# Attention tails, first bf16 queries and the slot bias: a later turn, another engine and a row of phi

## The chip, the cores and the metric

One core of a Trainium2 chip. The metric is the device time of one execution in microseconds (us). Engines: TensorE (PE; its weight loads are PEld), VectorE (DVE), ScalarE (ACT), GpSimd (POOL), and SyncE (SP), which issues most DMAs. The granted clock (PEclk) is what TensorE was given, 1.00 being full speed.

## What is computed

Four layers over x (16 x 128 tokens x 256), each a gated cross-attention to a context of the same shape and a gated mixture of experts:

```python
x = x + tanh(g_xattn[n]) * attention_n(layernorm(x), ctx, ...)
x = x + tanh(g_ffn[n]) * mixture_n(layernorm(x), ...)
...
# attention 0 to 2 (16 heads of 16); attention 1 adds a bias and a mask
scores = einsum("bhqd,bhkd->bhqk", Q, K) / sqrt(16)
out = einsum("bhqk,bhkd->bhqd", softmax(scores), V) @ Wo + bo
...
# mixture 2 (Soft): 64 experts of 32 slots = 2048 slots
logits = (einsum("tzd,ed->tze", x, phi_w) + phi_b).reshape(t, z, 64, 32)
D, C = softmax(logits, axis=3), softmax(logits, axis=2)
X = tanh(normalised(clip(einsum("tznp,tzd->npd", D, x))))
Y = einsum("npd,ndH->npH", X, expert_w) + expert_b
out = einsum("tznp,npH->tzH", C, Y)
```

Mixture 0 sends a token to one of 8 experts, mixture 1 to two of 8 and a shared one; attention 3 (WideAttention) has heads of 64; the last mixture (Peer) picks among 1024 pairs of keys.

## The kernel before

The sequence is cut into B = 16 tiles of 128 tokens, which stay in SBUF in f32 (x_residual). Each stage (Begin, SmallAttention 0, Moe 0, SmallAttention 1, Moe 1, SmallAttention 2, Soft, WideAttention, Peer) writes its own queue of instructions for each engine; the order is written out by hand, in loops, and engines meet at semaphores only. An engine that waits holds everything behind it in its queue.

**Layernorm of a tile** is spread over four engines: VectorE sums (`ln_stats`, L147 and L149), GpSimd takes the power of the variance (`ln_power`, L154 and L156), VectorE applies (`ln_apply`, L162, makes x_normed), TensorE turns (`ln_turn`, L137, two transposes), ScalarE copies the result to x_normed_T (`ln_keep`, L177).

**SmallAttention** walks through 32 units u = 0 to 31: tile b = u//2, half of the heads m = u%2. In a unit TensorE makes scores from bf16 copies of queries and keys (`pe_scores_for_max`, L431); VectorE takes row maxima from them (`dve_max`, row_max, L597, two instructions); TensorE makes the scores again in f32, less the maxima, transposed (L445, L449); ScalarE takes exp (L549); TensorE multiplies by the values (L472). Per tile there follow VectorE's division (L621, L623), the out projection (L483), and VectorE's `dve_out`: x_residual L182, which also waits for GpSimd's addition of the gated bias (x_gated, L738), and the sums for the next layernorm. Tiles are projected in groups of four (q, k: L409, v: L400): a projection of a later group stands at the end of some unit (list `behind`).

**Queries** come out of the q projection; ScalarE writes them in f32 as four parts of 128x512 for each m (L536), and GpSimd casts a whole m to bf16 (L687, 128x2048), for which the scores L431 wait.

**The tail of the stage before** is done inside the attention. The first four tiles are finished before unit 0; the rest in units 0 to 11: `tail_steps` gives two tiles to units 0 and 2 and one to the others. In the steps of tile k VectorE adds the expert outputs of tile k (L1592, gathered by GpSimd's DMAs L1525) and takes its sums, and applies the norm to tile k-2; TensorE turns tile k-2 and ScalarE copies it. On TensorE this stands ahead of the unit's scores:

```python
for u in range(units + 8):
    ...
    for k in self.tail_steps(u):
        self.tail.tail_pe(k, self.group, B)
    if u < units:
        self.pe_scores_for_max(u)
```

VectorE does the tail of a unit ahead of the unit's maxima in the same way. So does GpSimd: `ln_power`, then the gathers for a later tile, then x_gated, then the casts.

**Soft** has phi (256 x 2048) in SBUF, loaded by SyncE in attention 2 after the last tile of the tail is taken. For a tile and each of four parts of 512 slots TensorE multiplies x_normed_T by phi (L1732: two calls, each f32 one recorded as two matmuls, so four) and adds the bias by a matmul of ones with three bf16 parts of phi_b (L1733). VectorE takes expert_max (L1916); TensorE takes that off in the same bank (L1739), ScalarE takes exp, VectorE divides; TensorE sums tokens into slots (L1785). The three parts are made by `BiasParts` in attention 0: a load, five VectorE operations, a store.

## Time and profile before

| | us |
|---|---|
| median of three runs | 2356.72 (2356.42 to 2361.83) |
| the profiled execution | 2353.06 |
| its span | 2351.6, granted clock 0.942 |
| TensorE busy | 2090.6 (89%) |
| VectorE busy | 1243.2 (53%) |
| ScalarE busy | 736.7 (31%) |
| GpSimd busy | 508.7 (22%) |

Stages in the profile, in us from its start: attention 0 to 205, mixture 0 to 475, attention 1 to 705, mixture 1 to 1048, attention 2 to 1262, Soft to 1755 (its logits to about 1530), attention 3 to 2151, Peer to the end.

How to read it: busy shares are averages over stages with different limits. A wait is the idle time of an engine ahead of an instruction, and is put down to the instruction whose semaphore came last. In a timeline "[7.34 <-DVE x_normed L162]" means that the engine was idle for 7.34 us before this start and that VectorE's L162 ended this. Names are those of the program's buffers, `bank` is a PSUM bank, L12 a line of the kernel; xN is a number of instructions, and a group of them is given by its first start and its sum.

### The profile page before, as it was taken

To read this page: it belongs to the slowest core of one execution; us is meant where nothing else is said; L and a number is where in the kernel's file an instruction comes from. 1 tells how busy PE (TensorE), PEld (TensorE's weight loads), DVE (VectorE), ACT (ScalarE), POOL (GpSimd) and SP (SyncE) were. 2 spreads that over 40 slices of the span, in tenths; PEclk is the share of its full clock that TensorE was granted. 3 is DMA by queue.
4 is the path that set the end of the run, shared out by engine and by line. 5 is a ranking of instruction groups with operands and counts; after the bars stand their busy time and mean duration, and the time that the engine had idled before them with its cause. 6 is when DMAs were issued, how large, how long until landed. Compare 5 with 4: busy or idle time off the path is not lost.

```text
span 2351.6 us, 39168 instructions
## 1 busy us (share of the span) xinstructions
PE 2090.6 (89%) x15625; PEld 1528.2 (65%) x15625; DVE 1243.2 (53%) x2705; ACT 736.7 (31%) x1465; POOL 508.7 (22%) x737
## 2 busy tenths in 40 slices
PE   6898799867989999985897899988999999998887
PEld 3455688733559999963553355567876777775587
DVE  3565122256784222235566977757743545455587
ACT  3432121133421111123333333412224443332563
POOL 2321200064433200036221332310000000000365
PEclk9998899978998999987899999999999999998889
DMA  2003677410105399931100111394300000000000
GB/s 95 2 2 108 255 292 278 167 34 14 42 10 199 123 324 342 327 121 41 37 2 21 70 72 54 117 331 179 108 19 1 1 1 1 1 20 1 1 17 21
DMA packets 63995, 226.35 MB, mean 96 GB/s; under 512 B 13876, under 2 KB 38980, under 8 KB 48840
## 3 DMA queue, kind: packets, MB, share of 16 engines
q1 hardware_dynamic: 59208, 211.27, 25.1%
q0 software_dynamic: 4608, 12.59, 1.6%
q8 instruction: 125, 2.05, 0.3%
q14 instruction: 54, 0.44, 0.1%
HBM read 182.40 MB, written 41.43 MB: 95 GB/s over the span
## 4 chain that ended last, share of the span: by engine, by line
PE 78%; DVE 10%; issue 4%; POOL 4%; ACT 3%; DMA 2%; SPq 0%; DVEq 0%; POOLq 0%; ACTq 0%
PE bank L1239 14%; PE bank L1253 7%; PE bank L868 5%; PE bank L1785 5%; PE bank L1843 5%; PE bank L449 4%; PE bank L472 4%; PE bank L1732 4%; PE bank L137 3%; PE bank L409 3%; PE bank L926 3%; PE bank L936 3%; PE bank L861 2%; PE bank L445 2%; PE bank L483 2%
## 5 line engine op out<-in xcount | busy, mean ns | idle before, releaser
L1239 PE MATMUL bank<-block_T,expert_w 128*128 128x128 f32 (+1 forms) x2352 | 279.2, 277 | 1.6 <-issue 1.6
L1239 PEld LDWEIGHTS bank<-block_T,expert_w 128*128 128x128 f32 (+1 forms) x2352 | 270.6, 188 | 14.1 <-issue 9.3
L1441 DVE TENSOR_TENSOR hidden<-silu,bank 128x256 f32<-128x256 f32 x202 | 78.5, 389 | 282.3 <-ACT silu L1329 282.3
L154 POOL TENSOR_SCALAR ln_var_eps<-ln_mean_var 128x1 f32<-128x1 f32 x128 | 31.3, 245 | 861.9 <-DVE ln_mean_var L149 861.6
L1329 ACT ACTIVATE silu<-bank 128x256 f32<-128x256 f32 x202 | 72.3, 358 | 402.6 <-PE bank L1239 401.2
L137 PE MATMUL bank<-identity,x_normed 128*128 128x128 f32 x256 | 57.8, 314 | 115.7 <-DVE x_normed L162 105.9
L182 DVE SCALAR_TENSOR_TENSOR x_residual<-bank,gates,x_residual 128x256 f32<-128x256 f32 x80 | 38.7, 484 | 229.5 <-PE bank L483 111.8
L597 DVE TENSOR_REDUCE row_max<-bank 128x4 bf16<-128x512 f32 x192 | 123.1, 683 | 58.8 <-PE bank L431 58.2
L1525 POOL DMA_INDIRECT gathered<-sorted_y,pos_int x48 | 48.7, 1015 | 475.6 <-DMA sorted_y<-block_out 464.0
L1253 PE MATMUL bank<-expert_w,hidden 128*128 128x256 f32 (+1 forms) x588 | 141.6, 383 | 0.0
L137 PEld LDWEIGHTS bank<-identity,x_normed 128*128 128x128 f32 x256 | 32.7, 154 | 152.1 <-issue 107.9
L1732 PE MATMUL bank<-phiT,x_normed_T 128*128 128x512 f32 x256 | 128.1, 624 | 0.0
L1785 PE MATMUL bank<-x_normed,dispatch 128*128 128x256 f32 x512 | 119.0, 388 | 3.0 <-DVE dispatch L1935 3.0
L549 ACT ACTIVATE probsT<-bank 128x512 f32<-128x512 f32 x128 | 69.5, 595 | 164.0 <-PE bank L449 163.7
L449 PE MATMUL bank<-queries_of_one_head,keys_T 64*128 64x512 f32 x384 | 120.3, 706 | 0.0
L1038 DVE RECIPROCAL recips<-bank 128x512 f32<-128x512 f32 x32 | 107.4, 3358 | 21.8 <-PE bank L926 21.8
L177 ACT ACTIVATE x_normed_T<-bank 128x256 f32<-128x256 f32 x128 | 49.0, 384 | 223.1 <-PE bank L137 222.5
L1253 PEld LDWEIGHTS bank<-expert_w,hidden 128*128 128x128 f32 (+1 forms) x588 | 105.0, 190 | 19.0 <-issue 8.1
L1843 PE MATMUL bank<-slot_outputs,combineT 128*128 128x256 f32 x512 | 113.9, 381 | 0.0
L2036 POOL TENSOR_TENSOR slot_logits<-slot_logits,slot_max 128x2048 f32<-128x2048 f32 x16 | 72.3, 4520 | 188.5 <-DVE slot_max L1923 188.5
L1785 PEld LDWEIGHTS bank<-x_normed,dispatch 128*128 128x128 f32 x512 | 99.2, 195 | 19.2 <-issue 4.6
L1843 PEld LDWEIGHTS bank<-slot_outputs,combineT 128*128 128x128 f32 x512 | 96.7, 191 | 12.6
(280 smaller groups left out, 4120.7 us busy)
## 6 DMA issues: line engine op xcount, KB each, us to landing
expert_w<-in_L_experts SPq DMA_DIRECT2D x39, 1536.0 KB, 9.0
expert_w<-in_L_experts SPq DMA_DIRECT2D x23, 2176.0 KB, 8.7
combine_exp_rows<-slot_logits SPq DMA_DIRECT2D x16, 1024.0 KB, 3.9
expert_w<-in_expert_w SPq DMA_DIRECT2D x11, 1024.0 KB, 8.3
dispatch<-combine_exp_rows SPq DMA_DIRECT2D x10, 1024.0 KB, 4.9
block_rows<-sorted_x SPq DMA_DIRECT2D x62, 128.0 KB, 8.5
sorted_y<-block_out SPq DMA_DIRECT2D x62, 128.0 KB, 8.8
slot_logits<-combine_exp_rows SPq DMA_DIRECT2D x6, 1024.0 KB, 4.8
```

Source lines behind the costliest of these rows:

```text
L137: return self.nc.tensor.transpose(out, in_, self.ident)
L449: mm = t.matmul(c.banks[2 + j].rearrange("p (h q) -> p h q", h=4), self.kT[g % 2][r, m, ts], self.q4[g % 2][r, m, :, ts], start=False, sto ...
L472: mm = t.matmul(c.banks[o][32 * j:32 * j + 32, cols], w, self.probs[u % 2][:, j // 2, 2 * (j % 2) + ab, :], start=m == 0 and part == 0 and ...
L597: v.tensor_reduce(self.maxes[u % 2][:, j, :], c.banks[j].rearrange("p (h k) -> p h k", h=4), AX.X, ALU.max).then_inc(*(self.maxed if j els ...
L868: mm = t.matmul(bank[:, 0:self.tok], w[:, k, m * P:(m + 1) * P], src[:, k, g * self.tok:(g + 1) * self.tok], start=k == 0, stop=k == KD - 1)
L1038: v.reciprocal(self.recips, c.banks[5]).then_inc(*c.vstep.up())
L1239: mm = t.matmul(c.banks[o][0:m, at:at + P], w[:, col:col + m], x_in[:, k, :], start=k == 0, stop=k == KD - 1)
L1253: mm = t.matmul(c.banks[o][:, 0:D], self.hid[s % 2][0:m, n, :], w[0:m, col:col + D], start=n == 0, stop=n == self.chunks - 1)
L1441: v.tensor_tensor(self.hid[s % 2][0:m, gr[0]:gr[0] + len(gr), :], self.silu[number % 2][0:m, 0:size].rearrange("p (c t) -> p c t", t=P), c ...
L1732: t.matmul(c.banks[j], c.xnT[:, k, b * P:(b + 1) * P], self.phi[:, k, cs], start=k == 0, stop=False)
L1785: mm = t.matmul(c.banks[o][:, i * D:(i + 1) * D], self.disp[b % self.nd][:, (j + i) * P:(j + i + 1) * P], c.xn[:, b, :], start=b == tiles[ ...
L1843: mm = t.matmul(c.banks[o][:, 0:D], self.combT[b % 2][:, s, :], self.yt[:, s, :], start=s == 0, stop=s == ST - 1)
```

## The change

Three edits:

1. In attentions 0, 1 and 2 TensorE turns, and ScalarE copies, tile k-3 in the step of tile k instead of tile k-2; the list of steps is one unit longer. VectorE and GpSimd keep their order.
2. The bf16 copies of the first group's queries are made by VectorE, part by part as ScalarE writes them, in place of GpSimd's two casts.
3. Soft's bias becomes a row of phi. A normalised token sums to zero over its 256 features, so taking phi's first row off all its rows leaves the product as it was and makes the first row zero; that row then holds phi_b, and row 0 of x_normed_T is set to 1 (ScalarE: scale 0, bias 1 on the first partition). GpSimd subtracts in units 16 to 23 of attention 2; a 1 MB broadcast of the first row is loaded ahead of phi; SyncE loads phi_b when the subtraction is done. The matmuls L1733 and `BiasParts` go.

```diff
 # Begin and Moe, the same in both
     def tail_pe(self, k, lo, hi):
-        if lo <= k - 2 < hi:
-            self.c.ln_turn(self.s + 1, k - 2)
+        if lo <= k - 3 < hi:
+            self.c.ln_turn(self.s + 1, k - 3)
 
     def tail_act(self, k, lo, hi):
-        if lo <= k - 2 < hi:
-            self.c.ln_keep(self.s + 1, k - 2)
+        if lo <= k - 3 < hi:
+            self.c.ln_keep(self.s + 1, k - 3)
...
 # SmallAttention
-        steps = (2, 1, 2, 1) + (1,) * 8
+        steps = (2, 1, 2, 1) + (1,) * 9
...
         if b % self.group == 0:
-            t.wait_ge(*self.q_rough.at(self.count_of[g, "q", m]))
+            t.wait_ge(*(self.q_rough.at(self.count_of[g, "q", m] - KD) if g else self.q_first.at(m + 1)))
...
     def dve_project(self, x):
         c, v, (g, kind, bi) = self.c, self.c.nc.vector, x
+        if (g, kind) == (0, "q"):
+            for i in range(4):
+                v.wait_ge(*self.first_copies[g, bi, i])
+                v.tensor_copy(self.qb4[0][:, bi, i, :], self.q4[0][:, bi, i, :]).then_inc(*(self.q_first if i == 3 else c.vstep).up())
...
-            if u == 12:
-                self.ahead.ahead_dve()
...
     def pool_project(self, x):
-        if kind != "q":
+        if kind != "q" or n == 0:
             return
...
             for x in self.behind[u]:
                 self.pool_project(x)
+            self.ahead.ahead_pool(u)
...
 # ln_keep
+        if s == Soft.s:
+            a.activation(self.xnT[:, 0, b * P:(b + 1) * P], bank[:, 0:P], ACT.Identity, scale=self.not_first,
+                         bias=self.ident[:, 0:1]).then_inc(*self.astep.up())
+            a.activation(self.xnT[:, 1, b * P:(b + 1) * P], bank[:, P:2 * P], ACT.Copy).then_inc(*self.xnT_ready[s % 2].up())
+            return
...
 # Soft
-        self.phib = c.high("phi_b_parts", [3, SLOTS], BF16)
+        self.phi_first = c.high("phi_first_row", [P, SLOTS])
...
     def ahead_sp(self):
         q = self.c.nc.sync
-        q.dma_start(self.phib, self.c.bias_parts.dram).then_inc(*self.phi_loaded.up())
+        q.dma_start(self.phi_first, self.c.d["phiT"][0:1, 0, :].to_broadcast([P, SLOTS])).then_inc(*self.phi_loaded.up())
         q.dma_start(self.phi, self.c.d["phiT"]).then_inc(*self.phi_loaded.up())
+
+    def ahead_pool(self, u):
+
+        g, n = self.c.nc.gpsimd, u - 16
+        if n == 0:
+            g.wait_ge(*self.phi_loaded.at(2))
+        if 0 <= n < 8:
+            part, cs = self.phi[:, n // 4, n % 4 * 512:(n % 4 + 1) * 512], slice(n % 4 * 512, (n % 4 + 1) * 512)
+            g.tensor_tensor(part, part, self.phi_first[:, cs], ALU.subtract).then_inc(*self.phi_less_first.up())
...
         for k in range(KD):
-            t.matmul(c.banks[j], c.xnT[:, k, b * P:(b + 1) * P], self.phi[:, k, cs], start=k == 0, stop=False)
-        t.matmul(c.banks[j], c.onesb[0:3, 0:P], self.phib[:, cs], start=False, stop=True).then_inc(*self.logits_made.up())
+            mm = t.matmul(c.banks[j], c.xnT[:, k, b * P:(b + 1) * P], self.phi[:, k, cs], start=k == 0, stop=k == KD - 1)
+        mm.then_inc(*self.logits_made.up())
...
     def pe(self):
-        t.wait_ge(*self.phi_loaded.at(2))
+        t.wait_ge(*self.phi_less_first.at(8))
+        t.wait_ge(*self.bias_row_loaded.at(1))
...
     def sp(self):
+        q.wait_ge(*self.phi_less_first.at(8))
+        q.dma_start(self.phi[0:1, 0, :], c.d["phi_b"]).then_inc(*self.bias_row_loaded.up())
```

How it moves instructions, at three places. TensorE in attention 0 from the end of unit 0, where L431 are the scores of a unit and L137 is a turn; before:

```order
L137 MATMUL bank<-identity_53,x_normed_50 128x128 x2
L431 MATMUL bank<-keys_bf_36_114,ueries_of_one_head_bf_38_116 128x128 x8
L445 MATMUL bank<-minus_identity_56,row_max_122 128x128 x8
L449 MATMUL bank<-queries_of_one_head_118,keys_T_110 128x512 x2
L409 MATMUL bank<-context_T_52,wk_101 128x512 x2
L400 MATMUL bank<-wv_102,context_T_52 128x256 x2
L137 MATMUL bank<-identity_53,x_normed_50 128x128 x4
L431 MATMUL bank<-keys_bf_36_114,ueries_of_one_head_bf_38_116 128x128 x8
```

and with the change (L431 is now L439, the other lines of the attention are 8 higher too, L137 is L138):

```order
L439 MATMUL bank<-keys_bf_35_114,ueries_of_one_head_bf_37_116 128x128 x8
L453 MATMUL bank<-minus_identity_56,row_max_122 128x128 x8
L457 MATMUL bank<-queries_of_one_head_118,keys_T_110 128x512 x2
L417 MATMUL bank<-context_T_52,wk_101 128x512 x2
L408 MATMUL bank<-wv_102,context_T_52 128x256 x2
L138 MATMUL bank<-identity_53,x_normed_50 128x128 x4
L439 MATMUL bank<-keys_bf_35_114,ueries_of_one_head_bf_37_116 128x128 x8
```

The turn ahead of the second unit's scores is gone; two turns stand ahead of the third unit's, of tiles 4 and 5 instead of 5 and 6.

VectorE ahead of the first maxima of attention 2, where L162 is x_normed and L1592 adds an expert's output; before:

```order
L162 TENSOR_SCALAR x_normed_50<-x_residual_49,ln_mean_var_64,ln_rstd_66 128x256 x3
L1592 SCALAR_TENSOR_TENSOR x_residual_49<-gathered_8055,token_weight_8045,x_residual_49 128x256
L1592 SCALAR_TENSOR_TENSOR x_residual_49<-gathered_8056,token_weight_8046,x_residual_49 128x256
L147 BN_STATS ln_stats_63<-x_residual_49 128x6
L149 BN_AGGR ln_mean_var_64<-ln_stats_63 128x2
L1592 SCALAR_TENSOR_TENSOR x_residual_49<-gathered_8057,token_weight_8045,x_residual_49 128x256
L1592 SCALAR_TENSOR_TENSOR x_residual_49<-gathered_8058,token_weight_8046,x_residual_49 128x256
L147 BN_STATS ln_stats_63<-x_residual_49 128x6
L149 BN_AGGR ln_mean_var_64<-ln_stats_63 128x2
L597 TENSOR_REDUCE row_max_8071<-bank 128x4 x2
```

and with the change (L591 is the new cast, L162 is L163, L1592 is L1601, L597 is L610):

```order
L163 TENSOR_SCALAR x_normed_50<-x_residual_49,ln_mean_var_65,ln_rstd_67 128x256 x3
L591 CAST ries_of_one_head_bf_143_8075<-queries_of_one_head_8077 128x512 x8
L1601 SCALAR_TENSOR_TENSOR x_residual_49<-gathered_8065,token_weight_8055,x_residual_49 128x256
L1601 SCALAR_TENSOR_TENSOR x_residual_49<-gathered_8066,token_weight_8056,x_residual_49 128x256
L148 BN_STATS ln_stats_64<-x_residual_49 128x6
L150 BN_AGGR ln_mean_var_65<-ln_stats_64 128x2
L1601 SCALAR_TENSOR_TENSOR x_residual_49<-gathered_8067,token_weight_8055,x_residual_49 128x256
L1601 SCALAR_TENSOR_TENSOR x_residual_49<-gathered_8068,token_weight_8056,x_residual_49 128x256
L148 BN_STATS ln_stats_64<-x_residual_49 128x6
L150 BN_AGGR ln_mean_var_65<-ln_stats_64 128x2
L610 TENSOR_REDUCE row_max_8081<-bank 128x4 x2
```

Eight casts stand now between the last x_normed of the first group and the tail of tiles 4 and 5, which is ahead of the first maxima.

TensorE at the start of Soft, where L1733 is the bias and L1739 takes expert_max off; before:

```order
L137 MATMUL bank<-identity_53,x_normed_50 128x128 x4
L1732 MATMUL bank<-phiT_8063,x_normed_T_51 128x512 x2
L1733 MATMUL bank<-phi_b_parts_8064,ones_bf_10_58 128x512
L1732 MATMUL bank<-phiT_8063,x_normed_T_51 128x512 x2
L1733 MATMUL bank<-phi_b_parts_8064,ones_bf_10_58 128x512
L1732 MATMUL bank<-phiT_8063,x_normed_T_51 128x512 x2
L1733 MATMUL bank<-phi_b_parts_8064,ones_bf_10_58 128x512
L1739 MATMUL bank<-expert_max_14062,minus_identity_56 128x512
L1732 MATMUL bank<-phiT_8063,x_normed_T_51 128x512 x2
L1733 MATMUL bank<-phi_b_parts_8064,ones_bf_10_58 128x512
L1739 MATMUL bank<-expert_max_14062,minus_identity_56 128x512 x3
L1732 MATMUL bank<-phiT_8063,x_normed_T_51 128x512 x2
```

and with the change (L1732 is L1723, L1739 is L1730):

```order
L138 MATMUL bank<-identity_53,x_normed_50 128x128 x4
L1723 MATMUL bank<-phiT_8073,x_normed_T_51 128x512 x6
L1730 MATMUL bank<-expert_max_14109,minus_identity_56 128x512
L1723 MATMUL bank<-phiT_8073,x_normed_T_51 128x512 x2
L1730 MATMUL bank<-expert_max_14109,minus_identity_56 128x512 x3
L1723 MATMUL bank<-phiT_8073,x_normed_T_51 128x512 x6
```

The bias matmuls are gone, and groups of phi matmuls follow on each other.

## Rows read from the trace of the kernel before

**Rows 1.** Windows: length, busy PE, PEld, DVE, ACT, POOL (instructions), PEclk, DMA share, GB/s
```profile
28.25:106.02 77.77, 61.20 (x644) 34.62 (x646) 43.07 (x93) 30.00 (x56) 21.00 (x38) 0.93 0.01 1
486.08:589.43 103.35, 72.13 (x646) 37.57 (x646) 61.85 (x120) 31.24 (x54) 51.62 (x97) 0.80 0.08 22
613.78:661.42 47.64, 43.88 (x490) 25.09 (x489) 37.27 (x64) 19.45 (x32) 21.68 (x46) 1.00 0.06 15
1059.94:1156.04 96.10, 66.23 (x618) 36.36 (x622) 52.55 (x103) 28.61 (x54) 43.68 (x58) 0.74 0.15 48
1174.06:1216.15 42.09, 40.05 (x481) 23.91 (x476) 25.64 (x45) 18.31 (x32) 9.69 (x14) 1.00 0.01 2
```

**Rows 2.** TensorE's waits (us, times, longest): the first, second, fourth stretch of group 1
```profile
PE bank L137 <- DVE x_normed L162: 16.1, 11, 3.7
...
PE bank L137 <- DVE x_normed L162: 30.8, 12, 4.6
...
PE bank L137 <- DVE x_normed L162: 29.0, 10, 7.3
```

**Rows 3.** VectorE's waits, 20 to 112, 475 to 600, 1048 to 1160 us
```profile
DVE row_max L597 <- PE bank L431: 11.0, 11, 1.4
...
DVE row_max L597 <- PE bank L431: 22.9, 13, 2.6
...
DVE row_max L597 <- PE bank L431: 19.4, 13, 2.6
```

**Rows 4.** Timeline, attention 2, unit 7: start, length, engine, line, [idle before <- what ended it]
```profile
1114.78 0.48 DVE L182 SCALAR_TENSOR_TENSOR x_residual<-bank,gates,x_residual 128x256 f32<-128x256 f32 x1 [6.73 <-POOL x_residual L738]
...
1117.43 0.38 DVE L162 TENSOR_SCALAR x_normed<-x_residual,ln_mean_var,ln_rstd 128x256 f32<-128x256 f32 x1
...
1117.95 0.66 PE L137 MATMUL bank<-identity,x_normed 128*128 128x128 f32 x2 [7.34 <-DVE x_normed L162]
...
1119.20 1.29 DVE L597 TENSOR_REDUCE row_max<-bank 128x4 bf16<-128x512 f32 x2 [1.39 <-PE bank L431]
```

**Rows 5.** Windows, Soft mixture (columns as group 1)
```profile
1330.00:1520.00 190.00, 188.16 (x632) 108.72 (x633) 149.39 (x151) 73.20 (x105) 50.07 (x12) 0.99 0.16 64
```

**Rows 6.** Timeline, attention 2, before and at its first scores
```profile
1054.31 1.01 DVE L1592 SCALAR_TENSOR_TENSOR x_residual<-gathered,token_weight,x_residual 128x256 f32<-128x256 f32 x2 [5.05 <-DMA gathered<-sorted_y,pos_int]
...
1057.34 1.89 POOL L687 CAST _of_one_head_bf<-queries_of_one_head 128x2048 bf16<-128x2048 f32 x1 [1.05 <-ACT queries_of_one_head L536]
...
1059.29 0.61 PE L431 MATMUL bank<-keys_bf,_of_one_head_bf 64*128 64x128 bf16 x8 [2.58 <-POOL _of_one_head_bf L687]
```

**Rows 7.** Lines, 1262 to 1580 us: xcount | busy, mean ns | idle before
```profile
L1965 DVE TENSOR_SCALAR slot_sums<-slot_sums 128x512 f32<-128x512 f32 x8 | 3.4, 427 | 0.3
```

**Rows 8.** Timeline of TensorE in a tile of the Soft mixture
```profile
1375.56 1.98 PE L1732 MATMUL bank<-phiT,x_normed_T 128*128 128x512 f32 x4
...
1377.79 1.98 PE L1732 MATMUL bank<-phiT,x_normed_T 128*128 128x512 f32 x4
...
1379.71 0.39 PE L1733 MATMUL bank<-phi_b_parts,ones_bf 3*128 3x512 bf16 x1
1380.02 0.39 PE L1739 MATMUL bank<-expert_max,minus_identity 128*128 128x512 bf16 x1
```

**Rows 9.** Timeline of TensorE's weight loads, q projection of attention 2
```profile
1091.71 0.19 PEld L409 LDWEIGHTS bank<-x_normed_T,wq 128*128 128x128 f32 x1 [0.24 <-issue]
```

**Rows 10.** Lines, 1262 to 1580 us
```profile
L1739 PE MATMUL bank<-expert_max,minus_identity 128*128 128x512 bf16 x64 | 22.8, 389 | 16.4 <-DVE expert_max L1916 16.4
...
L2036 POOL TENSOR_TENSOR slot_logits<-slot_logits,slot_max 128x2048 f32<-128x2048 f32 x16 | 72.3, 4520 | 188.5 <-DVE slot_max L1923 188.5
```

**Rows 11.** DMA, 1130 to 1150 us: all that moved, phi among it
```profile
DMA packets 151, 2.13 MB, mean 106 GB/s; under 512 B 19, under 2 KB 19, under 8 KB 22
```

**Rows 12.** Timeline, attention 2, unit 5: GpSimd and VectorE
```profile
1096.09 1.88 POOL L687 CAST _of_one_head_bf<-queries_of_one_head 128x2048 bf16<-128x2048 f32 x1
...
1096.28 1.84 DVE L162 TENSOR_SCALAR x_normed<-x_residual,ln_mean_var,ln_rstd 128x256 f32<-128x256 f32 x1
```

More of the change, by code:

```diff
@@ L70, in __init__ @@
         self.sixteens = self.sb("sixteen_of_64", [P, 4])
+        self.not_first = self.sb("all_but_first", [P, 1])
         self.gates = self.sb("gates", [P, 8])
@@ L495, in pe @@
             if x[1:] == ("q", 0):
-                for k in range(self.group + 2):
+                for k in range(self.group + 3):
                     self.tail.tail_pe(k, 0, self.group)
@@ L537, in act_project @@
                          bias=self.bq4[:, m, i:i + 1]).then_inc(*(self.q_kept if i == 3 else c.astep).up())
+            self.first_copies[g, m, i] = (self.q_kept if i == 3 else c.astep).now()
     def act_exp(self, u):
@@ L561, in act @@
             if x[1:] == ("q", 0):
-                for k in range(self.group + 2):
+                for k in range(self.group + 3):
                     self.tail.tail_act(k, 0, self.group)
@@ L1137, in __init__ @@
         self.routed_tiles = 0
-    def ahead_dve(self):
-        if self.layer == 0:
-            self.c.bias_parts.dve()
+    def ahead_pool(self, u):
+        pass
     def ahead_sp(self):
         c, q = self.c, self.c.nc.sync
-        if self.layer == 0:
-            c.bias_parts.sp()
         q.dma_start(self.router, c.d[f"L{self.layer}_router"]).then_inc(*self.router_loaded.up())
@@ L1615, in tail_pe @@
     def tail_pe(self, k, lo, hi):
-        if lo <= k - 2 < hi:
-            self.c.ln_turn(self.s + 1, k - 2)
+        if lo <= k - 3 < hi:
+            self.c.ln_turn(self.s + 1, k - 3)
     def tail_act(self, k, lo, hi):
-        if lo <= k - 2 < hi:
-            self.c.ln_keep(self.s + 1, k - 2)
-class BiasParts:
-    def __init__(self, c):
-        self.c = c
-        c.limit = SBUF_END
-        self.y, self.part = c.high("slot_bias", [ST, P]), c.high("slot_bias_parts", [ST, 3, P], BF16)
-        self.dram = c.dram("phi_b_parts", [3, SLOTS], BF16)
-        self.loaded, self.split, self.stored = (c.named("slot_bias_loaded", 16), c.named("slot_bias_split"),
-                                                c.named("slot_bias_stored", 16))
-    def dve(self):
-        v, c = self.c.nc.vector, self.c
-        v.wait_ge(*self.loaded.at(1))
-        for n in range(3):
-            v.tensor_copy(self.part[:, n, :], self.y).then_inc(*(self.split if n == 2 else c.vstep).up())
-            if n < 2:
-                v.wait_ge(*c.vstep.now())
-                v.tensor_tensor(self.y, self.y, self.part[:, n, :], ALU.subtract).then_inc(*c.vstep.up())
-                v.wait_ge(*c.vstep.now())
-    def sp(self):
-        c, q = self.c, self.c.nc.sync
-        q.dma_start(self.y, c.d["phi_b"].rearrange("a (s p) -> (a s) p", p=P)).then_inc(*self.loaded.up())
-        q.wait_ge(*self.split.at(1))
-        q.dma_start(self.dram.rearrange("n (s p) -> s n p", p=P), self.part).then_inc(*self.stored.up())
-        q.wait_ge(*self.stored.at(1))
+        if lo <= k - 3 < hi:
+            self.c.ln_keep(self.s + 1, k - 3)
 class Soft:
```

21 lines of the change are left out of this document (11 added, 10 removed).

## The prediction

> **What bounds the kernel now.** I read the busy shares by stretch first, then the waits of TensorE and VectorE in the same stretches, then the timeline where one wait begins and ends. In an attention the reader is to compare two kinds of stretch: the first twelve units, which carry the tail of the stage before, and later units without a tail. Without a tail TensorE is busy 40.05 of 42.09 us (95%; attention 2, whose share I take for attention 0 too) and 43.88 of 47.64 us (92%; attention 1), with a granted clock of 1.00. With the tail it is busy 61.20 of 77.77, 72.13 of 103.35 and 66.23 of 96.10 us, and the granted clock is 0.93, 0.80 and 0.74 [rows 1]. So these 277 us have a bound of another kind than the rest. The waits name it: TensorE waits 16.1, 30.8 and 29.0 us there, 11, 12 and 10 times, ahead of the turn L137 for x_normed from VectorE [rows 2]; and VectorE in turn waits 11.0, 22.9 and 19.4 us ahead of row_max L597 for the scores L431, which stand behind that turn [rows 3]. The timeline shows one such round: VectorE is held 6.73 us for x_residual, does two tiles' sums and x_normed at 1117.43, only then can TensorE turn it (1117.95, after 7.34 us idle), make scores, and VectorE takes the maxima at 1119.20 after 1.39 us idle [rows 4]. The two engines work in turn where they could work side by side.
>
> In the Soft mixture TensorE is the bound by itself: between 1330 and 1520 us it is busy 188.16 of 190 us, VectorE 149.39 [rows 5]. There an instruction less on TensorE is time.
>
> **The turn one unit later.** No instruction is added or removed: TensorE's turn and ScalarE's copy of tile k-3 stand where those of k-2 stood; VectorE's and GpSimd's order of the tail is the same. When TensorE reaches the turn, x_normed was made a unit earlier, so the scores no longer wait for this unit's tail. The q projection of the next group takes its last tile one unit later; that tile is turned at the start of the unit in whose end the projection stands, with scores, values and a score pass between, so I cost that at nothing; without this cover TensorE would wait out the turn and the copy, some 1.25 us (as long as from turn to maxima in [rows 4], 1117.95 to 1119.20), three times in an attention.
>
> What it gives: if TensorE reaches in the tail stretches the share it has without a tail, they take 61.20/0.95 = 64.4, 72.13/0.92 = 78.4 and 66.23/0.95 = 69.7 us, that is 13.4, 25.0 and 26.4 us less, **64.8 us** in all. Can VectorE keep up? Its busy time there, 43.07, 61.85 and 52.55 us, would be 67, 79 and 75% of the new stretches; in the stretch of attention 1 without tails it runs at 37.27 of 47.64, 78%, with TensorE still at 92% [rows 1]. So it can, with little left. Bounds: from above all of TensorE's waits, 16.1 + 30.8 + 29.0 = 75.9 us [rows 2], and a few more if matmuls that ran at the granted clock of 0.74 to 0.93 run at 1.00, the higher of the two levels (2.4 against 1.2 GHz), once TensorE stands idle less. From below half of 64.8, if VectorE and GpSimd hold each other instead. VectorE's own waits for scores, 53.3 us [rows 3], lie between the two ends, as 64.8 does.
>
> What is late next: x_residual with its bias from GpSimd, the 6.73 us at the head of [rows 4]. GpSimd serves in order, behind its bf16 cast, which waits for ScalarE's queries, which wait for TensorE; this shrinks with TensorE's waits but does not go. I take 4 us back for it.
>
> **First queries by VectorE.** In each of three attentions two casts of 128x2048 leave GpSimd, 1.89 us each; TensorE's first scores waited 2.58 us for the first of them [rows 6]. In their place come eight casts of 128x512 on VectorE, each waiting for its ScalarE copy. No row has this cast on VectorE; the nearest is a 128x512 f32 operation between SBUF tensors, 427 ns [rows 7], a quarter of GpSimd's cast is 473 ns, and I take 0.43. Eight are 3.4 us. But their place matters more: in attentions 1 and 2 they stand on VectorE ahead of the tail of tiles 4 and 5. Before, VectorE did these (from 1054.31, two tiles of about 1.5 us) while GpSimd waited for the queries and cast them [rows 6]. Now they queue behind the casts and ahead of the first row_max, so scores start earlier and the first maxima later, by up to 4 us in attention 2, 2 in attention 1, 0 in attention 0, where no such tail is ready earlier. The next units have slack for part of it: I charge 3 us in all, between a gain of 2.6 (the wait gone) and a loss of 6.
>
> So the tails give 64.8 - 4 - 3 = **58 us**.
>
> **The bias as a row.** 64 bf16 matmuls L1733 go; all matmuls L1732 stay. In a tile, two of the four bias matmuls stand between groups of four phi matmuls (each group is recorded as x4), two ahead of a L1739. Group to group takes 2.23 us (1375.56 to 1377.79) [rows 8]; four f32 matmuls of this size in a row take 4 x 0.43 = 1.72 (a load of 0.19 and a gap of 0.24) [rows 9]; so 0.51 goes at each of these. From a bias matmul to the L1739 behind it, 1379.71 to 1380.02, are 0.31, say 0.32. A tile is shorter by 2 x 0.51 + 2 x 0.32 = 1.66 us. The last twelve of sixteen tiles are TensorE's: 19.9 us. The first four are VectorE's, which shows in the 16.4 us that L1739 waits for expert_max, nearly all of it there [rows 10]; I take 2 us for them and take 2 off for waits on expert_max in the rest, as VectorE is at 79%. **20 us**; bounds 12 (half the gain of later tiles lost to expert_max) and 26.6 (16 x 1.66).
>
> The Trainium skill, page TensorE: Matmul & The Clock Gate, section Back-to-back issue gap, has N/2.4 + 2.5 ns for one matmul, 216 ns for 512 columns; estimated by it 64 of them are 13.8 us and the sum would end 6 us higher. The rows decide, since they hold what stands around this matmul too.
>
> What is added for it: eight subtractions on GpSimd in units 16 to 23 of attention 2; a 128x2048 one took 4520 ns [rows 10], a quarter is 1.13 us, so 9 us on an engine busy 9.69 of 42.09 us there [rows 1]; nothing on the path. ScalarE's copy of a tile is split in two, on an engine that is busy 73.20 of 190 us [rows 5]. A 1 MB broadcast goes ahead of phi on SyncE's queue; the 2.13 MB that carry phi moved within 20 us at a mean of 106 GB/s [rows 11], so 3.1 MB need under 30 us even at that mean, and GpSimd asks for them seven units after they are issued, 37 us at the 42.09/8 = 5.3 us of a unit without a tail [rows 1]. The phi_b row is loaded by a queue that has nothing due. Five small VectorE operations and a round trip of two loads in attention 0 go: at most 5 x 0.43 = 2.1 us, at least 0, I take 1.
>
> **Sum.** 58 + 20 + 1 = 79 us off the profiled execution's 2353.06 us: 2274. The median of the three runs, 2356.72, is 3.7 above that execution, so **2278 us**.
>
> **Rivals.** *Half the tail gain* (2310 us): VectorE becomes the bound of the tails. For it: VectorE's waits for GpSimd (6.73 us) and its 79% share in attention 1; against it: the stretch of attention 1 that runs at 78% already. 2353 - 32.4 + 7 - 21 + 3.7. Chance 0.18. With no gain in the tails, 2336 us, 0.04: that is also the case in which the turn is not moved where it counts.
>
> *Shared port* (2287 us): GpSimd's subtractions hold VectorE. An x_normed that began 0.19 us after a GpSimd cast took 1.84 us where others take 0.38 [rows 12, 4]. If each of the eight subtractions held VectorE for its whole 1.13 us and VectorE were on the path, 9 us come back. Against it: VectorE is busy 25.64 of 42.09 us there [rows 1]. Chance 0.10. The Trainium skill, page SBUF — State Buffer, section SBUF: two separate sides, says that VectorE and GpSimd share a port pair as a lock that is held for the whole instruction, and that VectorE's f32 copies between SBUF tensors keep GpSimd from writing DMA descriptors; it speaks against this change. By that rule, the trace agrees with the first half (1.84 against 0.38); no run here shows the second.
>
> *Soft gains nothing* (2298 us): L1739 waits for expert_max as much longer as TensorE comes earlier. For it the 16.4 us of waits; against it VectorE's 79%. Chance 0.05.
>
> *Slower* (over 2364 us): GpSimd in unit 16 of attention 2 stands in order ahead of its bias addition and variance power, and waits there for the 3 MB. Before, no engine waited for phi until the mixture. Once it lands later than 37 us after its issue, each us blocks x_residual, then VectorE, then TensorE; it takes 37 + 79 + 7 = 123 us, 25 GB/s, to end slower. That is a quarter of the mean in [rows 11]. Chance that this wait is long enough to eat the gain: 0.06, of which 0.02 end within 0.3% and 0.04 slower.
>
> **How the numbers follow.** The forecast has what is left, 0.57, and for itself 2262 to 2294. The range goes from 2252 (all of TensorE's waits gone, 75.9, Soft 26.6) to 2316, which takes in half the tail gain and leaves out the cases of no gain and of slower. A measurement here can tell about 0.3%, 7 us, from no change. Faster: all but the last rival, 0.94; same 0.02; slower 0.04.
>
> **What would show it.** Right: TensorE's wait for x_normed ahead of the turn falls from 75.9 us in the three stretches to under 20, granted clocks in the tails rise above 0.9, tail stretches of about 66, 80 and 73 us, a Soft tile 1.66 us shorter and no L1733 row; the first row_max of attention 2 later than the first scores by casts and two tails. Wrong: row_max in the tails led by idle time that ends with x_residual, not scores (half the gain); expert_max waits of over 1 us in late tiles (Soft); a GpSimd wait for phi_loaded, with all engines idle behind it (slower); a long subtraction beside a long VectorE operation (port).

## The result: 60 us less, 19 less than forecast

The changed kernel takes 2296.47 us (median of four runs, 2295.61 to 2296.96) against 2356.57 us before (2356.02 to 2361.83): a ratio of 0.974, 95% interval 0.9723 to 0.9757. The forecast was 2278 with a range of 2252 to 2316. In the profiled executions the span fell from 2351.6 to 2294.4 us, by 57.2 us; the sum below is made in these two.

The tail stretches of the changed kernel, from the first maxima to those of unit 12, in the windows of the trace (columns as in [rows 1]):

```profile
28.55:96.15 67.60, 58.33 (x640) 33.34 (x642) 41.55 (x88) 29.69 (x55) 20.99 (x38) 0.97 0.01 2
481.94:564.61 82.67, 67.62 (x644) 35.94 (x645) 60.88 (x120) 28.67 (x52) 49.03 (x95) 0.81 0.10 27
1040.46:1112.37 71.91, 55.19 (x618) 30.84 (x622) 52.62 (x103) 27.55 (x54) 40.98 (x55) 0.91 0.22 78
```

They answer to the first, second and fourth row of [rows 1]: 77.77, 103.35 and 96.10 us became 67.60, 82.67 and 71.91; the granted clock rose from 0.93 to 0.97 and from 0.74 to 0.91 in attentions 0 and 2, and stayed (0.80, 0.81) in attention 1. TensorE's waits in the same three stretches, to be held against [rows 2]:

```profile
PE bank L138 <- DVE ln_mean_var L150: 4.5, 3, 3.2
...
PE bank L138 <- DVE x_normed L163: 0.5, 1, 0.5
...
PE bank L138 <- DVE ln_mean_var L150: 7.4, 3, 4.1
...
PE bank L138 <- DVE x_normed L163: 2.3, 1, 2.3
...
PE bank L138 <- DVE ln_mean_var L150: 8.0, 3, 6.7
...
PE bank L138 <- DVE x_normed L163: 2.2, 3, 1.1
```

The wait for x_normed fell from 75.9 to 5.0 us. Ahead of the same turn stands a new one, 19.9 us: for L150, VectorE's last step of the sums behind an out projection. The turn needs a PSUM bank, the out projections use the same two banks, and a bank comes free only when VectorE has taken that projection in and summed it (`freed` in `pe_out_project`). The three longest of these waits, one in each attention, are 3.18, 4.11 and 6.66 us, 14.0 of the 19.9. Right ahead of the end of each, VectorE stood idle for GpSimd's addition of the gated bias (L749, L738 before): 4.54, 2.86 and 2.92 us. So up to 9.0 of the 14.0 us go back to GpSimd; the rest is other work of VectorE in this time. The one of attention 2:

```profile
1079.15 0.95 POOL L1534 DMA_INDIRECT gathered<-sorted_y,pos_int  x1 [0.30 <-issue]
1080.12 0.73 POOL L749 TENSOR_TENSOR x_residual<-x_residual,gated_bo 128x256 f32<-128x256 f32 x1
...
1080.96 0.48 DVE L188 SCALAR_TENSOR_TENSOR x_residual<-bank,gates,x_residual 128x256 f32<-128x256 f32 x1 [2.92 <-POOL x_residual L749]
...
1082.18 0.69 PE L138 MATMUL bank<-identity,x_normed 128*128 128x128 f32 x2 [6.66 <-DVE ln_mean_var L150]
```

GpSimd comes to its addition behind its gathers here, and behind its cast in attentions 0 and 1; VectorE takes the projection in only then, and 1.2 us later TensorE has the bank. VectorE's wait for scores ahead of the maxima, which was 11.0, 22.9 and 19.4 us [rows 3], is in these stretches:

```profile
DVE row_max L610 <- PE bank L439: 4.8, 6, 1.4
...
DVE row_max L610 <- PE bank L439: 5.6, 5, 2.5
...
DVE row_max L610 <- PE bank L439: 0.6, 1, 0.6
```

Where the 57.2 us come from, read at the starts of row maxima, of first q projections and of slot maxima in both traces:

| stretch | before | changed | less by |
|---|---|---|---|
| start to first maxima, attention 0 | 28.25 | 28.55 | -0.3 |
| tail, attention 0 (units 0 to 12) | 77.77 | 67.60 | 10.2 |
| unit 12 to the first q projection of attention 1 | 370.22 | 373.81 | -3.6 |
| q projection to first maxima, attention 1 | 9.84 | 11.98 | -2.1 |
| tail, attention 1 | 103.35 | 82.67 | 20.7 |
| unit 12 to the first q projection of attention 2 | 461.21 | 463.01 | -1.8 |
| q projection to first maxima, attention 2 | 9.30 | 12.84 | -3.5 |
| tail, attention 2 | 96.10 | 71.91 | 24.2 |
| unit 12 to the first slot maxima of Soft | 119.98 | 118.22 | 1.8 |
| slot maxima of tiles 0 to 5 | 74.67 | 75.96 | -1.3 |
| slot maxima of tiles 5 to 15 | 165.13 | 152.52 | 12.6 |
| to the end | 835.8 | 835.3 | 0.5 |

**The first maxima of attention 1.** The timeline of the changed kernel, VectorE's casts (L591), TensorE's scores (L434 adds the bias, L439 are the scores) and the maxima:

```profile
476.63 0.43 DVE L591 CAST s_of_one_head_bf<-queries_of_one_head 128x512 bf16<-128x512 f32 x1 [0.24 <-ACT queries_of_one_head L544]
...
477.11 0.61 PE L434 MATMUL bank<-bias_qk,identity_bf 128*128 128x512 bf16 x2 [0.49 <-DVE s_of_one_head_bf L591]
...
477.65 0.40 PE L439 MATMUL bank<-keys_bf,s_of_one_head_bf 64*128 64x128 bf16 x8
...
479.48 0.43 DVE L591 CAST s_of_one_head_bf<-queries_of_one_head 128x512 bf16<-128x512 f32 x1 [0.24 <-ACT queries_of_one_head L544]
...
481.94 1.25 DVE L610 TENSOR_REDUCE row_max<-bank 128x4 bf16<-128x512 f32 x2
...
483.34 1.01 PE L434 MATMUL bank<-bias_qk,identity_bf 128*128 128x512 bf16 x2 [5.29 <-DVE row_max L610]
```

TensorE has the first scores ready at about 478; VectorE casts until 479.9, each cast paced by ScalarE, then does two tiles of the tail, and takes the maxima only at 481.94. The next scores wait 5.29 us for that.

**Soft, a late tile.** TensorE and VectorE in one of the tiles 5 to 15:

```profile
1389.33 5.31 PE L1723 MATMUL bank<-phiT,x_normed_T 128*128 128x512 f32 x12
...
1394.48 0.38 PE L1730 MATMUL bank<-expert_max,minus_identity 128*128 128x512 bf16 x1
...
1395.14 1.23 DVE L1927 TENSOR_TENSOR dispatch<-dispatch,expert_sum 128x1024 f32<-128x1024 f32 x1
...
1396.28 1.87 DVE L1908 TENSOR_REDUCE expert_max<-slot_logits 128x16 bf16<-128x512 f32 x3
...
1397.01 0.39 PE L1730 MATMUL bank<-expert_max,minus_identity 128*128 128x512 bf16 x1 [0.44 <-DVE expert_max L1908]
```

Twelve phi matmuls run in a row, 5.15 us to the L1730 behind them; L1733 has no row any more. Then L1730 waits 0.44 us for expert_max, which VectorE can't give earlier. A tile takes 15.25 us, where it took 16.51.

**Soft, an early tile** (the first of 16), in the changed kernel:

```profile
1234.52 4.51 POOL L2028 TENSOR_TENSOR slot_logits<-slot_logits,slot_max 128x2048 f32<-128x2048 f32 x1 [14.92 <-DVE slot_max L1915]
...
1235.84 4.27 DVE L1927 TENSOR_TENSOR dispatch<-dispatch,expert_sum 128x1024 f32<-128x1024 f32 x1
...
1240.03 0.67 DVE L1908 TENSOR_REDUCE expert_max<-slot_logits 128x16 bf16<-128x512 f32 x1
...
1240.76 0.61 PE L1730 MATMUL bank<-expert_max,minus_identity 128*128 128x512 bf16 x1 [4.49 <-DVE expert_max L1908]
...
1241.16 3.29 PE L1723 MATMUL bank<-phiT,x_normed_T 128*128 128x512 f32 x4
...
1242.25 1.23 DVE L1927 TENSOR_TENSOR dispatch<-dispatch,expert_sum 128x1024 f32<-128x1024 f32 x1
```

GpSimd's subtraction of the slot maxima starts at 1234.52; VectorE's first division of the tile (L1927) starts 1.3 us later and takes 4.27 us, to 1.1 us past the end of the subtraction, where others take 1.23 (the second one of the tile, 1242.25). Behind it expert_max is late. TensorE's rows in the same place before:

```profile
1286.16 0.39 PE L1739 MATMUL bank<-expert_max,minus_identity 128*128 128x512 bf16 x1 [3.12 <-DVE expert_max L1916]
...
1286.39 1.88 PE L1732 MATMUL bank<-phiT,x_normed_T 128*128 128x512 f32 x4
```

TensorE, whose logits are ready sooner now, waits 4.49 us for expert_max where it waited 3.12, and the four matmuls behind the wait take 3.29 us where they took 1.88, at a granted clock of 0.57 against 1.00. So VectorE sets the first tiles, held in the same way before and after, and there the time that TensorE saved came back as a longer wait and as slower matmuls: this group takes 3.29 to 3.62 us in all of the first four tiles, before in one of them (3.26).

**What was added.** The phi loads (size, us to landing) and GpSimd's first subtraction in attention 2:

```profile
GB/s 0 0 0 0 0 0 0 0 0 0 0 0 0 0 218 426 404 502 415 437 371 371 502 393 131 44 0 0 0 0 0 0 0 0 11 0 22 0 0 0
...
phiT<-in_phiT SPq DMA_DIRECT2D x1, 2048.0 KB, 10.2
phi_first_row<-in_phiT SPq DMA_DIRECT2D x1, 1024.0 KB, 4.3
```

```profile
1139.61 1.26 POOL L1665 TENSOR_TENSOR phiT<-phiT,phi_first_row 128x512 f32<-128x512 f32 x1
```

The transfer of both lies in the slices from 1095 to 1105 us (the second view's row of GB/s, 0.75 us a slice from 1085 on), 34 us ahead of the first use at 1139.61. Eight subtractions of 1.26 us cost nothing: unit 16 to 24 of attention 2 take 42.09 us in both traces.

### The profile page after: what moved, and what is told of

The parts are those of the page before. It is cut to its first block, busy times and chain, and to the rows that moved or that the text cites. A ratio compares the mean times of both kernels' runs of the same rounds, so it can differ in the third digit from the quotient of the medians.

```text
span 2294.4 us, 39078 instructions
## 1 busy us (share of the span) xinstructions
PE 2051.6 (89%) x15561; PEld 1521.1 (66%) x15561; DVE 1252.2 (55%) x2725; ACT 738.5 (32%) x1481; POOL 507.5 (22%) x739
## 4 chain that ended last, share of the span: by engine, by line
PE 75%; DVE 11%; issue 5%; POOL 4%; ACT 3%; DMA 2%; SPq 0%; DVEq 0%; POOLq 0%; ACTq 0%
PE bank L1248 14%; PE bank L1262 7%; PE bank L880 5%; PE bank L1835 5%; PE bank L1776 5%; PE bank L457 4%; PE bank L480 4%; PE bank L417 3%; PE bank L138 3%; PE bank L938 3%; PE bank L948 3%; PE bank L873 2%; PE bank L453 2%; PE bank L2231 2%; PE bank L920 1%
## 5 line engine op out<-in xcount | busy, mean ns | idle before, releaser
L610 DVE TENSOR_REDUCE row_max<-bank 128x4 bf16<-128x512 f32 x192 | 122.8, 681 | 17.9 <-PE bank L439 17.2
L1723 PE MATMUL bank<-phiT,x_normed_T 128*128 128x512 f32 x256 | 123.0, 625 | 0.0
L138 PE MATMUL bank<-identity,x_normed 128*128 128x128 f32 x256 | 57.1, 311 | 73.2 <-DVE x_normed L163 35.3
L457 PE MATMUL bank<-queries_of_one_head,keys_T 64*128 64x512 f32 x384 | 115.3, 679 | 0.0
L1776 PEld LDWEIGHTS bank<-x_normed,dispatch 128*128 128x128 f32 x512 | 97.6, 192 | 18.4 <-issue 4.6
L1039 DVE TENSOR_REDUCE row_max<-bank 128x4 bf16<-128x512 f32 x64 | 41.2, 685 | 119.9 <-PE bank L901 119.9
L138 PEld LDWEIGHTS bank<-identity,x_normed 128*128 128x128 f32 x256 | 32.9, 152 | 108.2 <-issue 51.4
```

Of the source, the lines that this page charges most:

```text
L138: return self.nc.tensor.transpose(out, in_, self.ident)
L457: mm = t.matmul(c.banks[2 + j].rearrange("p (h q) -> p h q", h=4), self.kT[g % 2][r, m, ts], self.q4[g % 2][r, m, :, ts], start=False, sto ...
L610: v.tensor_reduce(self.maxes[u % 2][:, j, :], c.banks[j].rearrange("p (h k) -> p h k", h=4), AX.X, ALU.max).then_inc(*(self.maxed if j els ...
L1723: mm = t.matmul(c.banks[j], c.xnT[:, k, b * P:(b + 1) * P], self.phi[:, k, cs], start=k == 0, stop=k == KD - 1)
L1776: mm = t.matmul(c.banks[o][:, i * D:(i + 1) * D], self.disp[b % self.nd][:, (j + i) * P:(j + i + 1) * P], c.xn[:, b, :], start=b == tiles[ ...
```

## Experiments

Ratios are to the kernel before on the same chip, with their 95% intervals. The kernel before took 2359.07, 2361.91 and 2358.11 us (medians) beside the three groups of runs.

### The parts alone

Each of the three edits on the kernel before, and the changed kernel without its casts:

```diff
 e1: the kernel before
-        if lo <= k - 2 < hi:
-            self.c.ln_turn(self.s + 1, k - 2)
+        if lo <= k - 3 < hi:
+            self.c.ln_turn(self.s + 1, k - 3)
...
 e2: the kernel before
+        if (g, kind) == (0, "q"):
+            for i in range(4):
+                v.wait_ge(*self.first_copies[g, bi, i])
+                v.tensor_copy(self.qb4[0][:, bi, i, :], self.q4[0][:, bi, i, :]).then_inc(*(self.q_first if i == 3 else c.vstep).up())
...
 e3: the kernel before
-        t.matmul(c.banks[j], c.onesb[0:3, 0:P], self.phib[:, cs], start=False, stop=True).then_inc(*self.logits_made.up())
+        mm.then_inc(*self.logits_made.up())
...
 e4: the changed kernel
-        if (g, kind) == (0, "q"):
...
-        if kind != "q" or n == 0:
+        if kind != "q":
```

Left out here and in the diffs below: ScalarE's copy and the longer list of steps, which go with the turn (e1), TensorE's waits, which follow the casts (e2, e4, e6), and the rest of the third edit (e3).

The later turn (e1):

> The kernel before with the later turn alone. Theory: the turn carries nearly all that the attentions gave; with the changed kernel the three tail stretches (first to thirteenth row maxima) shrank by 10, 21 and 24 us, so this one ends 46 to 55 us below before, at 2302 to 2311 us, and its tail stretches are within 3 us of 67.6, 82.7 and 71.9. Rival: the later turn needs the casts on VectorE with it, since GpSimd's casts hold its tail; then it gains under 35 us (over 2321).

Measured: 2311.0 us, 0.9799 (0.9765 to 0.9833), 48 us below before. The three tails took 68.97, 80.25 and 75.49 us, the last 3.6 above the changed kernel's, a little more than expected. The theory holds; GpSimd's casts don't hold the turn.

The casts (e2):

> The kernel before with VectorE's first casts alone. Theory: the casts stand ahead of two tiles of the tail, the first maxima of attentions 1 and 2 come 2 to 4 us later and this is given back in part only; 0 to 6 us slower than before (2356 to 2363). Rival: the wait for GpSimd's casts was worth more than the casts cost; 2 to 8 us faster (2348 to 2354).

Measured: 2361.85 us, 1.0009 (0.9994 to 1.0024): no difference that can be told. From the first q projection to the first maxima it took 11.63 us in attention 1 and 12.84 in attention 2, where 9.84 and 9.30 stood, so the delay is there; the time doesn't show whether it stays.

The bias as a row (e3):

> The kernel before with the bias as a row of phi alone. Theory: Soft gives 13 us here too (1.8 us in the first tile, a loss of some 2 in the tiles 1 to 4 that VectorE sets, 1.26 in each of eleven late tiles), 2341 to 2345 us. Rival: the small gain of Soft comes from what the other two edits shift in it; then it gives the forecast 20 us or more, at most 2337.

Measured: 2344.73 us, 0.9944 (0.993 to 0.9958), 14 us below before. Soft's tiles run as in the changed kernel, 14.5 to 15.4 us for the first five and 15.25 for the late ones. The small gain of Soft is its own. The three edits alone add up to the whole: 48 us, 3 us lost and 14 us, against some 60.

The changed kernel without the casts (e4):

> The changed kernel with the first casts back on GpSimd. Theory: the casts cost 2.1 us ahead of attention 1 and 3.7 ahead of attention 2 that nothing gives back once the tails have no slack, so this kernel is 3 to 7 us faster than the changed one: 2289 to 2293 us. Rival: without them GpSimd's casts hold the first scores and its tail; 2 to 8 us slower: 2298 to 2304.

Measured: 2300.22 us, 0.9754 (0.9721 to 0.9787), against 0.974 for the changed kernel in its own runs and 0.973 (0.9714 to 0.9746) for it in the next group: the forecast 3 to 7 us in its favour didn't come. From the first q projection to unit 12 the three attentions took 79.66, 91.74 and 84.90 us, with the casts on VectorE 79.48, 94.65 and 84.75. So attention 2 gives its 3.5 us back in the tail (71.91 us against 75.60), and attention 1 does not. But behind unit 12 attention 1 took 114.44 us without the casts and 109.88 with them, at granted clocks of 0.94 and 0.98, so what e4 had gained there was gone again. Over the whole the intervals overlap; whether the casts gain or lose stays open, within some 3 us.

### The casts split and the scores first

The changed kernel again (e5), with GpSimd's cast for m = 1 (e6), and with the scores ahead of the turn (e7):

```diff
 e6: the changed kernel
-        if (g, kind) == (0, "q"):
+        if (g, kind, bi) == (0, "q", 0):
...
-        if kind != "q" or n == 0:
+        if kind != "q" or (n, m) == (0, 0):
...
 e7: the changed kernel
+            if u < units:
+                self.pe_scores_for_max(u)
             for k in self.tail_steps(u):
                 self.tail.tail_pe(k, self.group, B)
-            if u < units:
-                self.pe_scores_for_max(u)
```

> The changed kernel itself, on the chip of the three runs beside it, for comparison. Both theories: 0.972 to 0.977 of before.

Measured: 2298.16 us, 0.973 (0.9714 to 0.9746).

> The changed kernel with VectorE's casts for the first half of the heads (m = 0) only; GpSimd casts m = 1 as it did before. Theory: what the casts cost is the four for m = 1, which the first maxima don't need: the first maxima of attentions 1 and 2 come some 2.5 us earlier than with the changed kernel, and 2 to 5 us of it stay in the time. Rival: VectorE has slack behind the first maxima (attention 2 got its 3.6 us back by unit 12), or GpSimd's cast holds its tail instead: within 2 us of the changed kernel.

Measured: 2297.76 us, 0.9734 (0.9715 to 0.9753), the same as e5. The first maxima came earlier by 2.7 us in attentions 1 and 2 each, as expected; from the first q projection to unit 12 attention 1 kept 3.1 us of it (91.30 against 94.40), attention 2 0.5. The rest of attention 1 took 3 us more in this profile (114.51 us from unit 12 on against 111.44), of which below. By the time the rival stands.

> The changed kernel with TensorE's scores of a unit ahead of its turn of a tail tile. Theory: what is left of the turn's wait is for its PSUM bank, which the out projection before holds until VectorE has taken its sums (19.9 us in the three tail stretches of the changed kernel); with the scores ahead of the turn the maxima need not wait for it: 5 to 15 us faster than the changed kernel, tails of about 65, 79 and 68 us. Rival: VectorE sets the tails by now (62, 74 and 73% busy, and waiting for GpSimd's x_residual), so the bank's wait is idle time beside it: within 3 us.

Measured: 2294.33 us, 0.9709 (0.9693 to 0.9725), 3.8 us below e5: between the two. The tails took 66.16, 74.78 and 70.97 us, so the bank's wait was a bound in attention 1 (7.8 us shorter than e5's 82.56), and less so in the others (2.8 and 1.1 us; in attention 0 the first maxima come 1.7 us later, which leaves 1.1). Of the 7.8 us, 4.7 went again behind unit 12 of attention 1, in the clock's way shown below.

### Soft's first tiles

GpSimd's subtraction behind VectorE's second division, in all tiles with one buffer of slot maxima (e8), and in tiles 0 to 4 with two (e9):

```diff
 e8: the changed kernel
             g.wait_ge(*self.group_maxed.at(4 * b + 4))
+            g.wait_ge(*self.disp_made.at(b + 1))
...
 e9: the changed kernel
             g.wait_ge(*self.group_maxed.at(4 * b + 4))
+            if b < 5:
+                g.wait_ge(*self.disp_made.at(b + 1))
...
-            g.tensor_tensor(m, m, spread(self.smax), ALU.subtract).then_inc(*self.less_slot.up())
+            g.tensor_tensor(m, m, spread(self.smax[b % 2]), ALU.subtract).then_inc(*self.less_slot.up())
...
-        if b >= 1:
-            v.wait_ge(*self.less_slot.at(b))
-        v.tensor_reduce(self.smax, self.lg[b % self.nl].rearrange("p (n s) -> p s n", s=PSLOT), AX.X, ALU.max).then_inc(*self.slot_maxed.up())
+        if b >= 2:
+            v.wait_ge(*self.less_slot.at(b - 1))
+        v.tensor_reduce(self.smax[b % 2], self.lg[b % self.nl].rearrange("p (n s) -> p s n", s=PSLOT), AX.X, ALU.max).then_inc(*self.slot_maxed.up())
```

> The changed kernel with GpSimd's subtraction of the slot maxima in a tile of Soft behind VectorE's second division of that tile. Theory: in the tiles 0 to 4 VectorE's first division of a tile is held by that subtraction (4.2 us instead of 1.23), which makes these tiles VectorE's, so that TensorE's saved time turns into waits for expert_max and a lower granted clock; without it the first five tiles take about 12.5 us each instead of 15.2 and the kernel is 8 to 13 us faster than the changed one. Rival: the long divisions lie beside something else (ScalarE, the stores), and ScalarE's exp of the combine weights now comes later: within 3 us, or slower.

Measured: 2299.42 us, 0.9739 (0.9722 to 0.9755): no gain. The divisions are all 1.22 to 1.23 us, as the theory had it, but the first tiles take 14.56 us and the late ones 15.82. VectorE's waits in Soft's logits show why:

```profile
DVE slot_max L1915 <- POOL slot_logits L2029: 43.6, 15, 3.0
```

There is one buffer for the slot maxima; VectorE can't write the next ones before GpSimd has used the last, and GpSimd was now late. A wait took the place of the stall. With two buffers:

> The changed kernel with GpSimd's slot subtraction behind VectorE's second division in the tiles 0 to 4 only, and two buffers for the slot maxima, so that VectorE's next maxima don't wait for GpSimd (43.6 us of such waits in the run with one buffer). Theory: divisions of 1.23 us in these tiles, a tile of about 12.4 us in place of 15.2, later tiles at 15.25 as they are: 8 to 12 us below the changed kernel, a ratio to before of 0.968 to 0.970. Rival: the first tiles are bound by the order of ScalarE, whose combine exp waits for GpSimd: 0.972 to 0.975.

Measured: 2282.31 us, 0.9681 (0.9663 to 0.9699), some 12 us below the changed kernel (0.0049 of 2358, to e5's 0.973). Tile 1 in its timeline:

```profile
1250.32 1.23 DVE L1927 TENSOR_TENSOR dispatch<-dispatch,expert_sum 128x1024 f32<-128x1024 f32 x1
...
1253.69 1.23 DVE L1927 TENSOR_TENSOR dispatch<-dispatch,expert_sum 128x1024 f32<-128x1024 f32 x1
...
1255.09 4.54 POOL L2030 TENSOR_TENSOR slot_logits<-slot_logits,slot_max 128x2048 f32<-128x2048 f32 x1 [7.07 <-ACT slot_logits L1846]
...
1256.61 3.73 DVE L1915 TENSOR_REDUCE slot_max<-slot_logits 128x32 f32<-128x2048 f32 x1
```

Both divisions take 1.23 us, and the next slot maxima (1256.61) run beside the subtraction without being held. The first four tiles take 11.5 to 11.6 us, the fifth 12.55, the late ones 15.25 as before: from the slot maxima of tile 0 to those of tile 5 it is 58.90 us, 17.1 less than in the changed kernel. That is more than the 12 us of the medians, but within what their two intervals leave open. TensorE's waits for expert_max in Soft's logits fell from 28.5 to 13.6 us:

```profile
PE bank L1730 <- DVE expert_max L1908: 13.6, 25, 1.4
```

The theory holds, with more than it forecast for a tile. The second buffer alone would not do it: in the changed kernel VectorE has no wait for GpSimd ahead of the slot maxima.

### All together

The scores first with the casts split (e10), and both with the edit of e9 (e11), which are the diffs above on the changed kernel:

> The changed kernel with the scores ahead of the turn and GpSimd's casts for m = 1. Theory: what the two gave apart between the first q projection and unit 12 adds (attention 1: 7.6 and 3.1 us, attention 0 and 2: 1.1 and 0.5 at most), 4 to 10 us below the changed kernel: 0.969 to 0.971. Rival: they take the same idle time from VectorE: as with the scores first alone, 0.971.

Measured: 2287.54 us, 0.9703 (0.9685 to 0.9721). From the first q projection to unit 12: 78.19, 86.68 and 83.47 us, with the scores first alone 79.72, 86.79 and 83.81. The ratio lies within the theory's 0.969 to 0.971 and 0.0006 from that of the scores first alone, so the time does not decide. The stretch of attention 1, where 3.1 us more were to go and 0.1 went, speaks for the rival: there the two take the same idle time.

> All three edits of the two runs beside it. Theory: Soft and the attentions don't meet, the gains add: 12 to 20 us below the changed kernel, 0.964 to 0.968. Rival: where one of them gave nothing, as the other alone.

Measured: 2273.14 us, 0.9643 (0.9624 to 0.9662). The gains of Soft and of the attentions add; this version beats both kernels, the changed one by some 20 us (0.0087 of 2358).

### What the clock does beside it

Two stretches in which nothing was edited differ between traces. The router's first matmuls after attention 0 took 6.51 us before and 9.28 in the changed kernel (7.72 in e5, which is the same kernel); windows of the kernel before and of the changed one, from the turn ahead of them to the out projection behind:

```profile
205.80:213.48 7.68, 7.68 (x87) 7.31 (x86) 3.60 (x6) 0.62 (x2) 1.48 (x3) 0.93 0.01 2
```

```profile
195.98:206.43 10.45, 10.45 (x87) 10.08 (x86) 3.60 (x6) 0.61 (x2) 1.48 (x3) 0.67 0.01 2
```

TensorE is busy without a gap in both, with the same 87 matmuls, and the granted clock is 0.93 and 0.67, between its levels of 1.2 and 2.4 GHz. That is 2.8 of the 3.6 us lost ahead of attention 1. And from unit 12 of attention 1 to its last unit, where no edit touches TensorE's work, in windows of the kernel before, of e6 and of e7:

```profile
589.43:697.57 108.14, 94.73 (x1136) 55.55 (x1135) 87.06 (x152) 38.11 (x65) 46.60 (x103) 1.00 0.09 27
```

```profile
560.49:675.00 114.51, 100.99 (x1140) 58.27 (x1138) 87.16 (x152) 38.39 (x66) 46.62 (x103) 0.94 0.09 26
```

```profile
555.18:671.36 116.18, 102.75 (x1141) 59.00 (x1139) 87.16 (x152) 38.39 (x66) 46.62 (x103) 0.93 0.09 26
```

Some 1140 matmuls in each; TensorE is busy 94.73, 100.99 and 102.75 us, and the stretch takes 108.14, 114.51 and 116.18, at a granted clock of 1.00, 0.94 and 0.93 (the changed kernel: 109.88 at 0.98, e5: 111.44 at 0.97). So up to 8 us of a single profile are the clock's here. It needs no edit: e3 has the kernel before's instructions in this attention and took 114.28 us. But some kernels come out alike: e8 and e9, which have the changed kernel's instructions here, 111.67 and 111.48, and e10 and e11 108.39 both. So a gain in the tail of attention 1 can be lost behind it, and no run here shows what decides that. The tails scatter too: those of e3, where up to unit 12 only the bias parts of attention 0 are gone from the kernel before, took 79.28, 100.27 and 93.38 us, 4.3 less in sum. The runs of the kernel before lie up to 11.6 us apart (2352.84 to 2364.40 beside the first group), and a difference of 3 us between two medians is not to be leaned on.

## Why the prediction was right in kind and too large

The sum had 79 us; 57.2 came in the profile, 60.1 in the medians. Step by step:

- **The turn.** That TensorE's wait for x_normed holds the scores, and goes with the later turn, was right (75.9 to 5.0 us; e1 gives 48 us alone). The size was not: the tails were to shrink by 64.8 us and shrank by 55.0. The step that failed took TensorE's share without a tail, 95 and 92%, for what it would reach; it reached 86, 82 and 77%. The 64.8 us were all to be idle time of TensorE, and of that 36.6 went (77.7 to 41.0 us, length less busy time in the windows). The other 18.4 us are busy time: as many matmuls took 181.1 us where they took 199.6. The prediction named this ("a few more", with the clock) and put it at nothing in the sum, so that the tails came near the forecast is in part luck. Some 4 us of the 55.0 can be scatter between profiles, as the tails of e3 show. The clock in the tail of attention 1 was to rise above 0.9 and stayed at 0.81.
- **What is late next.** GpSimd's x_residual was named, at 4 us. That was right in kind and too small: up to 9.0 of the 19.9 us that TensorE waits for the PSUM bank go back to it. The bank itself, by which VectorE's lateness reaches the turn, was no part of the prediction. e7 shows that in attention 1 the bank's wait was a bound; no run makes GpSimd's addition earlier, so what that would give is not shown.
- **The casts.** The delay of the first maxima, up to 4 and 2 us, was right: 3.5 and 2.1. That 3 us of it stay in the end is not shown: attention 2 gives its part back, attention 1 loses some 3 us up to unit 12, and e4 is not faster without the casts.
- **The bias.** 20 us were forecast; 13.1 came in the profile (1.8, -1.3 and 12.6 in the table) and 14 in e3. The 1 us for the small VectorE operations in attention 0 can't be told from the rest. The price of the bias matmuls was right: a late tile is 1.26 us shorter and holds a new wait of 0.44 us for expert_max, 1.70 us in all where 1.66 were forecast. Of that wait the sum had 2 us, and 0.44 in each of ten late tiles are 4.4. What failed is the line on the first tiles: 2 us were to come, and 1.3 went, as VectorE's division is held there by GpSimd's subtraction and TensorE's gain turned into longer waits. The row that shows a held VectorE, 1.84 against 0.38 us [rows 12], was read for the new subtractions and not for the subtraction that already stood in Soft.
- **The rivals.** The shared port was looked for in attention 2, where the eight new subtractions cost nothing, and it was at work in Soft. The Trainium skill, page SBUF — State Buffer, section SBUF: two separate sides, has the port pair as a lock that one instruction holds to its end, taken by a VectorE operation with two SBUF inputs against a GpSimd operation that reads SBUF; by that rule the trace agrees (the division reads two SBUF tensors and ended 1.1 us after the subtraction; a sum, L1923 at 1.21 us, and in e9 the slot maxima at 3.73, with one input, ran beside it at their usual length). Its other half, that VectorE's f32 copies keep GpSimd from writing descriptors, is not seen where the two met in attention 1: the gather at 474.47 began 0.15 us ahead of a cast, and both kept their usual length, 0.95 and 0.43 us. GpSimd's wait for phi never came: it landed some 34 us ahead. Half the tail gain was too low for the time, 55.0 being 85% of 64.8, and near for the idle time alone, 36.6. *Soft gains nothing* was too low for Soft, and it is what the first five tiles did.
- **Outside the sum** 5.4 us went between the attentions and the mixtures, 2.8 of them at a lower granted clock in code that no edit touched.

## What to carry to other kernels

When a wait is taken away, ask what else the waiting instruction needs: here the turn also needed a bank that another step of the same engine holds until VectorE is done, and VectorE waited for GpSimd. Split a forecast gain into idle time and busy time, and hold each to its own row. A gain on one engine counts only in the tiles which that engine sets; look for the others first, and for a row there that is far above its usual length. The stall that was moved here (e8) came back as a wait for the one buffer behind it, and went only with a second (e9).
